# Sharing decoded weight chunks between two batches, and attention that begins 22 slots behind

## The chip, the core and the metric

The kernel runs on one core of one Trainium2 chip. The metric is the device time of one execution in microseconds (us). The core has five engines with a queue each: TensorE (PE in the rows; PEld is its loading of weights), VectorE (DVE), ScalarE (ACT), GpSimd (POOL) and SyncE (SP), which here issues the DMAs. They run side by side and wait for each other through semaphores.

## What is computed

One transformer layer over 16 batches of 256 tokens of width 256: a normalisation, then attention with 16 heads and a window, and beside it a feed-forward part whose three weight matrices come as 4-bit codes with a scale for each block of 32. Both results are added to x.

```python
xn = _layernorm(x, axis=-1)
# attention: B, S, D = 16, 256, 256; H = 16 heads of 16
q = xn @ Wq
kv_latent = xn @ Wkv                  # 64 wide
k, v = kv_latent @ Wk, kv_latent @ Wv
scores = where(mask, q k^T / 4, min)  # causal, a window of 128 and the first 16 tokens
attn_out = (softmax(scores) @ v) @ Wo
# feed-forward, MLP_DIM = 2048
Wg, Wu, Wd = dequant_nvfp4(...)       # LUT[4-bit code] * scale of its block of 32
gate, up = xn @ Wg.T, xn @ Wu.T
gelu = tanh(0.79788 * (gate + 0.044715 * gate ** 3)) * gate * 0.5 + gate * 0.5
out = x + attn_out + (gelu * up) @ Wd.T
```

## The kernel before

Each float32 product is made of float16 pieces: a value is split into hi and lo (ScalarE makes hi, VectorE or GpSimd lo), and a product takes three matmuls (hi hi, lo hi, hi lo). Weights are decoded once, in 8 chunks of 256 hidden units, and stay in w_hi and w_lo.

The order of the work is written by hand. The feed-forward part of a batch is cut into 16 steps of 128 hidden units, and there is one *slot* for each step: 256 slots and six to run out. Every engine has a function slot(n) with the instructions of that slot, in order. In slot n TensorE runs `gate_up(n)` (12 matmuls of 256 columns into one of the two banks gu) and `down(n - 2)` (6 matmuls, summed over a batch in the bank acc). Between them the step goes through ScalarE (`squares`), VectorE (`polynomial`, called poly(n) here, line 723), ScalarE (`tanhs`), VectorE (`twice_gelu`, line 729, and `gated`, line 737) and the split into i_hi and i_lo. In slot n VectorE does gelu and gate of step n - 1 and then poly(n); gate_up(n) waits for the gate of n - 2.

Attention is laid beside it. START[h] is the slot in which head h begins, `heads_of(n)` the heads of slot n. A head is `scores` (2 matmuls), two `maximum` on VectorE (line 716), two exponentials on ScalarE, the split of the probabilities (p_pieces), and a DMA that transposes a pair of heads (pT). After each fourth head `attend` runs 24 small matmuls into o_ps; after the last of a batch come `spread_sums`, the normalisation, and `project` (two times six matmuls into r_ps). START begins at slot 5 (LAG) and places one head in each slot, two in the ten slots of TWICE: five early ones, by which attention draws level with the feed-forward part, and five from 241 on, by which it ends early. The last head stands in slot 250.

The rows for the heads of batch b + 1 are made while batch b runs, at fixed steps i of its 16 slots (three later in batch 0): transposing tokens at i = 1, `latent` at 3, `queries` in two halves at 5 and 6, `keys` at 7, `values` at 13; the matching pieces on ScalarE and VectorE follow, and SP stores and loads the rows through device memory at i = 8 to 11. The projections of the batch before stand at i = 9 and 10, attends at i = 0, 4, 8 and 12.

In batch 0 the chunks are decoded just ahead of their use: slots 2c - 4 and 2c - 3 hold the decoding of chunk c on VectorE (`shifted`, moved, two instructions; `valued`, value; `scaled`, wf), ScalarE makes w_hi and GpSimd w_lo (`weights_lo`), and gate_up uses a chunk from slot 2c on. Ahead of slot 0 stand chunk 0 and 1 and all of batch 0's projections. The attention weights of q, kv, k and v are split there as well.

The listing below has the functions that the change touches, with the line numbers of the profile.

## Time and profile before

| | us |
|---|---|
| median of 3 runs | 771.54 (770.39 to 771.63) |
| the profiled execution | 771.75 |
| its span, first to last instruction | 769.9 |
| first instruction to poly(0) | 32.61 |
| slots 0 to 21, poly(0) to poly(22) | 87.89 |
| slots 22 to 248 | 625.24 |
| poly(249) to the end | 24.21 |

The span is what the trace covers. A slot is measured from one poly to the next, that is from one start of VectorE's line 723 to the next. Busy times of TensorE are modelled and overlap, so its work is better read from the starts of successive matmuls. The mean granted clock of TensorE over the span is 0.978 of full speed.

### The profile page before, as it was taken

What the parts mean: (1) busy time and instruction counts of PE and PEld (TensorE: products, weight loads), DVE (VectorE), ACT (ScalarE), POOL (GpSimd) and SP (SyncE); (2) the same over time, 40 slices, a digit from 0 to 9 for tenths busy, and PEclk for the clock granted to TensorE, in tenths of its full rate; (3) what the DMA queues carried; (4) which work ended last, traced back from release to release, by engine and by line L of the source; (5) the groups of instructions that cost most, each with busy time, mean ns of one, the idle gap of its engine ahead of it and who ended that gap; (6) DMA issues with size and microseconds to landing.
All of it is one profiled execution on the core that took longest, in us unless ns stands there. A gap on an engine that the chain in (4) does not pass through costs nothing.

```text
span 769.9 us, 21614 instructions
## 1 busy us (share of the span) xinstructions
PE 706.3 (92%) x7392; PEld 588.4 (76%) x7392; DVE 642.1 (83%) x2325; ACT 608.3 (79%) x1952; POOL 487.6 (63%) x612
## 2 busy tenths in 40 slices
PE   2476789899999999999999999999999999999877
PEld 1354567788888888888888888888888878888666
DVE  4898787888888888888888888888888888888876
ACT  5256788787888888888888888888888888888882
POOL 3188776665667666666667666666667666666663
PEclk9678899999999999999999999999999999999999
DMA  6741485659576776859676775868676685858543
GB/s 180 209 151 22 106 175 128 142 112 193 104 170 127 126 156 101 183 111 192 106 170 126 133 150 95 188 111 192 104 176 121 129 149 102 187 97 193 97 76 69
DMA packets 247537, 105.07 MB, mean 136 GB/s; under 512 B 203780, under 2 KB 241156, under 8 KB 247428
## 3 DMA queue, kind: packets, MB, share of 16 engines
q1 hardware_dynamic: 247148, 102.92, 65.1%
q8 instruction: 58, 0.95, 0.5%
q10 hardware_dynamic: 280, 0.79, 0.4%
q14 instruction: 51, 0.42, 0.2%
HBM read 32.37 MB, written 20.97 MB: 69 GB/s over the span
## 4 chain that ended last, share of the span: by engine, by line
DVE 42%; ACT 24%; issue 15%; PE 7%; DMA 5%; POOL 4%; SPq 2%; DVEq 0%; ACTq 0%; POOLq 0%
DVE chain L729 11%; ACT chain L509 11%; DVE chain L723 10%; ACT probs L491 8%; DVE inter L737 6%; DVE i_hi L744 4%; DMA pT<-p_pieces 4%; PE gu L833 3%; ACT chain L504 3%; DVE nmax L716 2%; DVE probs L716 2%; PE acc L833 2%; POOL i_lo L356 2%; DMA sc<-scales 1%; DVE moved L591 1%
## 5 line engine op out<-in xcount | busy, mean ns | idle before, releaser
L356 POOL TENSOR_TENSOR i_lo<-inter,i_hi 128x256 f16<-128x256 f32 x256 | 178.6, 698 | 243.5 <-DVE i_hi L744 224.5
L833 PE MATMUL gu<-xT_hi,w_hi 128*128 128x256 f16 x1024 | 282.9, 276 | 13.8 <-POOL w_lo L333 7.8
L491 ACT ACTIVATE probs<-probs,nmax 128x128 f32<-128x128 f32 (+1 forms) x512 | 229.5, 448 | 73.6 <-DVE nmax L716 73.2
L833 PE MATMUL gu<-xT_lo,w_hi 128*128 128x256 f16 x1024 | 282.6, 276 | 0.0
L833 PE MATMUL gu<-xT_hi,w_lo 128*128 128x256 f16 x1024 | 282.5, 276 | 0.0
L363 POOL TENSOR_TENSOR p_pieces<-probs,p_pieces 128x384 f16<-128x384 f32 x256 | 237.1, 926 | 10.7 <-ACT p_pieces L430 10.7
L716 DVE CUSTOM_DVE_ANT_0 probs<-sc_ps,mask 128x128 f32<-128x128 f32 (+1 forms) x512 | 178.6, 350 | 10.4 <-PE sc_ps L833 6.7
L729 DVE SCALAR_TENSOR_TENSOR chain<-chain,gu 128x256 f32<-128x256 f32 x256 | 107.6, 421 | 59.6 <-ACT chain L509 58.1
L833 PE MATMUL acc<-w_hi,i_hi 128*128 128x256 f16 x512 | 141.3, 276 | 9.8 <-POOL i_lo L356 9.0
L509 ACT ACTIVATE chain<-chain 128x256 f32<-128x256 f32 x256 | 106.5, 416 | 44.9 <-DVE chain L723 36.5
L833 PE MATMUL acc<-w_lo,i_hi 128*128 128x256 f16 x512 | 140.7, 275 | 0.0
L833 PE MATMUL acc<-w_hi,i_lo 128*128 128x256 f16 x512 | 140.7, 275 | 0.0
L430 ACT ACTIVATE p_pieces<-probs 128x384 f16<-128x384 f32 x256 | 130.9, 511 | 3.8 <-DMA pT<-p_pieces 2.9
L723 DVE SCALAR_TENSOR_TENSOR chain<-chain,gu 128x256 f32<-128x256 f32 x256 | 106.8, 417 | 27.3 <-ACT chain L504 26.4
L833 PEld LDWEIGHTS gu<-xT_hi,w_hi 128*128 128x128 f16 x1024 | 101.3, 99 | 31.2 <-issue 9.2
L833 PEld LDWEIGHTS gu<-xT_hi,w_lo 128*128 128x128 f16 x1024 | 101.5, 99 | 12.9
L833 PEld LDWEIGHTS gu<-xT_lo,w_hi 128*128 128x128 f16 x1024 | 101.5, 99 | 12.3
L737 DVE SCALAR_TENSOR_TENSOR inter<-chain,gu 128x256 f32<-128x256 f32 x256 | 106.6, 416 | 1.5 <-DVE chain L729 0.5
L504 ACT ACTIVATE chain<-gu 128x256 f32<-128x256 f32 x256 | 92.9, 363 | 11.1 <-PE gu L833 11.0
L833 PE MATMUL sc_ps<-k_stack,q_stack 128*128 128x128 f16 (+1 forms) x512 | 85.5, 249 | 16.7 <-DVE nmax L716 16.6
L491 ACT ACTIVATION_READ_ACCUMULATOR probs<-probs,nmax 128x1 f32 x512 | 95.8, 187 | 0.0
L744 DVE CAST i_hi<-inter 128x256 f16<-128x256 f32 x240 | 78.2, 326 | 10.8
(79 smaller groups left out, 909.7 us busy)
## 6 DMA issues: line engine op xcount, KB each, us to landing
q_rows<-q_pieces SPq DMA_DIRECT2D x16, 512.0 KB, 3.5
k_rows<-k_pieces SPq DMA_DIRECT2D x32, 256.0 KB, 3.5
q_stack<-q_rows SPq DMA_DIRECT2D x16, 512.0 KB, 5.2
k_stack<-k_rows SPq DMA_DIRECT2D x32, 256.0 KB, 5.6
x_in<-x SPq DMA_DIRECT2D x16, 256.0 KB, 3.4
x_res<-x SPq DMA_DIRECT2D x16, 256.0 KB, 3.2
out<-o_sb SPq DMA_DIRECT2D x15, 256.0 KB, 3.6
pk<-packed SPq DMA_DIRECT2D x7, 384.0 KB
```

Source lines behind the costliest of these rows:

```text
L356: nc.gpsimd.tensor_tensor(i_lo[:, n % 4, :], inter[:, n % 2, :], i_hi[:, n % 4, :], ALU.subtract).then_inc(i_split, 1)
L363: nc.gpsimd.tensor_tensor(pair[:, 3 * P:], probs[:, h % 4, :], pair[:, 0:3 * P], ALU.subtract).then_inc(p_split, 1)
L430: nc.scalar.activation(dst, src, ACT.Copy, scale=scale).then_inc(done, 1)
L491: op = nc.scalar.activation(probs[:, h % 4, c0:c1], probs[:, h % 4, c0:c1], ACT.Exp, bias=nmax[:, h % 2, t:t + 1], scale=-1.0, accum_out=r ...
L504: nc.scalar.activation(chain[:, n % 2, :], gu[n % 2][:, 0:S], ACT.Square, scale=GELU_CUBE ** 0.5 * MLP_DOWN).then_inc(sq_done, 1)
L509: nc.scalar.activation(chain[:, n % 2, :], chain[:, n % 2, :], ACT.Tanh, scale=GELU_SLOPE * MLP_DOWN).then_inc(th_done, 1)
L716: nc.vector.tensor_tensor_reduce(out=probs[:, h % 4, c0:c1], in0=sc_ps[:, c0:c1], in1=mask[:, c0:c1], scale=-1.0 / HD ** 0.5, scalar=3e38, ...
L723: nc.vector.scalar_tensor_tensor(out=chain[:, n % 2, :], in0=chain[:, n % 2, :], scalar=1.0, in1=gu[n % 2][:, 0:S], op0=ALU.add, op1=ALU.m ...
L729: nc.vector.scalar_tensor_tensor(out=chain[:, n % 2, :], in0=chain[:, n % 2, :], scalar=1.0, in1=gu[n % 2][:, 0:S], op0=ALU.add, op1=ALU.m ...
L737: nc.vector.scalar_tensor_tensor(out=inter[:, n % 2, :], in0=chain[:, n % 2, :], scalar=0.5 * MLP_DOWN * MLP_DOWN, in1=gu[n % 2][:, S:2 * ...
L744: nc.vector.tensor_copy(i_hi[:, n % 4, :], inter[:, n % 2, :]).then_inc(i_hi_done, 1)
L833: op = nc.tensor.matmul(out_, w, m, start=begin and j == 0, stop=end and j == len(terms) - 1, skip_group_check=loose)
```

## The change

For the first 32 slots the steps of batches 0 and 1 alternate in pairs: two slots of batch 0 with a chunk, then two of batch 1 with the same chunk (the table STEP). A chunk is therefore decoded every four slots (shift, value and scaling in one slot each, w_lo in the fourth), and it is decoded some five slots ahead. The output of batch 1's feed-forward part is summed in r_ps, which attention does not need yet.

Attention begins at slot 22 and its 256 heads are spread evenly to slot 248, so that every slot has one head and each seventh to eighth has two: 29 slots, 26, 34, 41, 49 and so on to 244. The rows of batch b are made from LATENT[b] = (its first head's slot) - 13 on, and the tokens are transposed at TOKENS[b]. The tokens have two buffers for loading and three for their transposed pieces, ffn has two. Ahead of slot 0 stand the tokens of two batches, chunk 0 and 1, and no projection; w_lo of chunk 0 is made by VectorE, the clearing of v_pad is moved to GpSimd, and the splits of the attention weights to slots 4 to 6 and 24, 25.

```diff
-LAG, LATE = 5, 3
-TWICE = (17, 21, 25, 29, 33, 241, 243, 245, 247, 249)
+STEP = [(n % 4 // 2, n // 4 * 2 + n % 2) for n in range(2 * STEPS)] + [divmod(n, STEPS) for n in range(2 * STEPS, STEPS * B)]
...
-    return [n for n in range(LAG, STEPS * B) for _ in range(1 + (n in TWICE))][:STEPS * B]
+LAG, END = 22, 248
+START = [round(LAG + h * (END - LAG) / (STEPS * B - 1)) for h in range(STEPS * B)]
+LATENT = [START[STEPS * b] - 13 for b in range(B)]
+def token_slots():
+    slots = [-2, -1]
+    for b in range(2, B):
+        n = {2: 15, 3: 33}.get(b, STEPS * (b - 2) + 9)
+        while any(abs(n - used) < 2 for l in LATENT for used in (l, l + 4)):
+            n += 1
+        slots.append(n)
+    return slots
...
             load_tokens(0)
+            load_tokens(1)
+            load_chunk(1)
+            load_chunk(2)
...
-            load_chunk(1)
-            load_tokens(1)
-            load_chunk(2)
             load_chunk(3)
-            store_queries(0)
-            store_keys(0)
-            load_queries(0)
-            load_keys(0)
...
-                if b == 0 and i % 2 == 0 and 0 < i // 2 and i // 2 + 1 < CHUNKS:
-                    weights_lo(i // 2 + 1)
+                if n % 4 == 3 and n // 4 + 2 < CHUNKS:
+                    weights_lo(n // 4 + 2)
...
-            weights_lo(0)
+            nc.gpsimd.memset(v_pad[:, :, :, :, :, :].rearrange("p c a t h d -> p (c a t h d)").bitcast(F32), 0.0).then_inc(padded, 1)
...
+                sums = r_ps if b == 1 else acc
+                nc.vector.scalar_tensor_tensor(out=ffn[:, b % 2, :], in0=sums[:, :], scalar=MLP_DOWN,
...
-                if b == 0 and i % 2 == 0 and c < CHUNKS:
-                    shifted(c)
-                    valued(c)
-                if b == 0 and i % 2 == 1 and c < CHUNKS:
-                    scaled(c)
+                c = n // 4 + 2
+                if c < CHUNKS:
+                    if n % 4 == 0:
+                        shifted(c)
+                    if n % 4 == 1:
+                        valued(c)
+                    if n % 4 == 2:
+                        scaled(c)
...
-                    if i == 1 + late:
-                        transpose_tokens(b + 1)
-                    if i == 3 + late:
-                        latent(b + 1)
-                    if i in (5 + late, 6 + late):
-                        queries(b + 1, i - 5 - late)
-                    if i == 7 + late:
-                        keys(b + 1)
-                    if i == 13:
-                        values(b + 1)
+                for b in range(B):
+                    if b > 1 and n == TOKENS[b]:
+                        transpose_tokens(b)
+                    if n == LATENT[b]:
+                        latent(b)
+                    if n in (LATENT[b] + 2, LATENT[b] + 3):
+                        queries(b, n - LATENT[b] - 2)
+                    if n == LATENT[b] + 4:
+                        keys(b)
+                    if n == LATENT[b] + 10:
+                        values(b)
```

On VectorE, the first two slots of the kernel before: shift, value and scaling (moved, value, wf) of chunk 2 stand around poly(0) (the first chain row), with the next chunk's shift and value right behind.

```order
L591 TENSOR_SCALAR moved<-pk 128x768 x2
L600 TENSOR_SCALAR value<-moved 128x1536
L622 BN_STATS bn<-x_in 128x6 x2
L723 SCALAR_TENSOR_TENSOR chain<-chain,gu0 128x256
L607 SCALAR_TENSOR_TENSOR wf<-value,sc 128x1536
L729 SCALAR_TENSOR_TENSOR chain<-chain,gu0 128x256
L737 SCALAR_TENSOR_TENSOR inter<-chain,gu0 128x256
L628 BN_AGGR mv<-bn 128x2 x2
L631 TENSOR_SCALAR nm<-mv 128x2
L632 TENSOR_SCALAR ve<-mv 128x2
L723 SCALAR_TENSOR_TENSOR chain<-chain,gu1 128x256
```

The same place of the changed kernel, slots 0 to 2 on VectorE:

```order
L598 TENSOR_SCALAR moved<-pk 128x768 x2
L739 SCALAR_TENSOR_TENSOR chain<-chain,gu0 128x256
L607 TENSOR_SCALAR value<-moved 128x1536
L745 SCALAR_TENSOR_TENSOR chain<-chain,gu0 128x256
L753 SCALAR_TENSOR_TENSOR inter<-chain,gu0 128x256
L739 SCALAR_TENSOR_TENSOR chain<-chain,gu1 128x256
L614 SCALAR_TENSOR_TENSOR wf<-value,sc 128x1536
L745 SCALAR_TENSOR_TENSOR chain<-chain,gu1 128x256
```

The three pieces of a chunk have moved apart, to one slot each, ahead of that slot's gelu.

On TensorE, the second half of the queries in a steady batch of the kernel before (m is the bank of row making, aw the attention weights): it follows down and is followed by the next scores.

```order
L833 MATMUL acc<-w_hi,i_lo 128x256
L833 MATMUL m1<-xT_hi,aw_hi 128x256
L833 MATMUL m1<-xT_lo,aw_hi 128x256
L833 MATMUL m1<-xT_hi,aw_lo 128x256
...
L833 MATMUL sc_ps<-k_stack,q_stack 128x128
L833 MATMUL sc_ps<-k_stack,q_stack 128x256
```

The same half in slot 40 of the changed kernel, on TensorE, with the 24 matmuls of an attend (o_ps) ahead of it:

```order
L845 MATMUL acc<-w_hi,i_lo 128x256
L976 MATMUL o_ps<-pT,v_pad 32x256 x12
L976 MATMUL o_ps<-pT,v_pad 32x128 x12
L845 MATMUL m<-xT_hi,aw_hi 128x256
L845 MATMUL m<-xT_lo,aw_hi 128x256
L845 MATMUL m<-xT_hi,aw_lo 128x256
...
L845 MATMUL sc_ps<-k_stack,q_stack 128x128
L845 MATMUL sc_ps<-k_stack,q_stack 128x256
```

Before, attend and queries stand in slots of their own; now both stand between one down and the next scores.

## Rows read from the trace of the kernel before

**Rows 1.** The page's chain of work that ended last, share by engine

```profile
DVE 42%; ACT 24%; issue 15%; PE 7%; DMA 5%; POOL 4%; SPq 2%; DVEq 0%; ACTq 0%; POOLq 0%
```

**Rows 2.** Busy us (instructions) by stretch; cut at poly 0, 22, 160, 176, 240, 249

```profile
core 0: us, PE busy (x) PEld busy (x) DVE busy (x) ACT busy (x) POOL busy (x), PEclk, DMA share, GB/s
0.00:32.61 32.61, 10.78 (x50) 7.11 (x50) 19.71 (x27) 12.24 (x14) 9.81 (x17) 0.90 0.64 182
32.61:120.50 87.89, 65.56 (x543) 50.40 (x544) 74.38 (x198) 60.29 (x177) 63.87 (x54) 0.84 0.50 119
120.50:500.29 379.79, 373.23 (x4031) 314.87 (x4030) 324.60 (x1258) 319.29 (x1052) 246.12 (x324) 1.00 0.71 142
500.29:543.54 43.25, 42.95 (x464) 36.38 (x463) 37.29 (x144) 36.46 (x121) 28.11 (x38) 1.00 0.69 142
543.54:716.84 173.30, 171.70 (x1851) 145.71 (x1849) 148.35 (x571) 145.83 (x481) 110.84 (x146) 1.00 0.70 140
716.84:745.74 28.90, 22.93 (x242) 18.37 (x240) 22.51 (x90) 24.98 (x86) 19.26 (x25) 1.00 0.60 106
745.74:769.95 24.21, 19.11 (x224) 15.54 (x221) 15.28 (x42) 9.18 (x26) 9.60 (x13) 1.00 0.24 56
```

**Rows 3.** Timeline of VectorE (start, us, instruction): poly 176, 177, then 247, 248

```profile
543.54 0.42 DVE L723 SCALAR_TENSOR_TENSOR chain<-chain,gu 128x256 f32<-128x256 f32 x1 [0.19 <-ACT chain L504]
546.15 0.42 DVE L723 SCALAR_TENSOR_TENSOR chain<-chain,gu 128x256 f32<-128x256 f32 x1 [0.21 <-ACT chain L504]
...
738.66 0.42 DVE L723 SCALAR_TENSOR_TENSOR chain<-chain,gu 128x256 f32<-128x256 f32 x1 [0.20 <-ACT chain L504]
742.20 0.42 DVE L723 SCALAR_TENSOR_TENSOR chain<-chain,gu 128x256 f32<-128x256 f32 x1
```

**Rows 4.** Timeline of TensorE, steady state: first matmul of each group, in order

```profile
509.54 0.27 PE L833 MATMUL acc<-w_hi,i_hi 128*128 128x256 f16 x1
...
510.28 0.68 PE L951 MATMUL o_ps<-pT,v_pad 128*32 128x256 f16 x24
510.89 0.34 PE L833 MATMUL sc_ps<-k_stack,q_stack 128*128 128x128 f16 x2
511.07 0.27 PE L833 MATMUL gu<-xT_hi,w_hi 128*128 128x256 f16 x1
...
512.38 0.27 PE L833 MATMUL acc<-w_hi,i_hi 128*128 128x256 f16 x1
...
513.03 0.27 PE L833 MATMUL m<-xT_hi,aw_hi 128*128 128x256 f16 x1
```

**Rows 5.** Start: timeline of VectorE, GpSimd, ScalarE; then groups of 0 to 120.5

```profile
8.87 1.16 DVE L591 TENSOR_SCALAR moved<-pk 128x768 int32<-128x768 int32 x2 [1.70 <-DMA sc<-scales]
10.06 0.96 DVE L600 TENSOR_SCALAR value<-moved 128x1536 uint16<-128x1536 uint16 x1
28.16 3.86 DVE L600 TENSOR_SCALAR value<-moved 128x1536 uint16<-128x1536 uint16 x1
28.12 3.09 POOL L333 TENSOR_TENSOR w_lo<-wf,w_hi 128x1536 f16<-128x1536 f32 x1 [9.87 <-ACT w_hi L430]
26.56 1.48 ACT L430 ACTIVATE w_hi<-wf 128x1536 f16<-128x1536 f32 x1 [0.70 <-DVE wf L607]
L833 PE MATMUL gu<-xT_hi,w_hi 128*128 128x256 f16 x92 | 28.8, 313 | 13.7 <-POOL w_lo L333 7.8 <-DVE inter L737 5.7
L591 DVE TENSOR_SCALAR moved<-pk 128x768 int32<-128x768 int32 x16 | 15.6, 1012 | 8.4 <-DMA sc<-scales 8.4
L607 DVE SCALAR_TENSOR_TENSOR wf<-value,sc 128x1536 f32<-128x1536 f16 x8 | 14.0, 1750 | 0.0
```

**Rows 6.** Two stretches of the start, as in rows 2

```profile
70.22:83.87 13.65, 8.61 (x71) 6.20 (x69) 12.94 (x28) 8.79 (x26) 11.84 (x7) 1.00 0.15 29
83.87:90.70 6.83, 5.14 (x25) 3.71 (x26) 3.30 (x14) 4.79 (x13) 5.19 (x6) 0.50 0.50 127
```

**Rows 7.** VectorE at the end: the last sum of attention

```profile
766.14 0.69 DVE L694 SCALAR_TENSOR_TENSOR ffn<-r_ps,x_res 128x512 f32<-128x512 f32 x1 [1.43 <-PE r_ps L833]
```

More of the change, by code:

```diff
@@ L89, in last_head, with used, last_step @@
     return START[STEPS * b + STEPS - 1]
+def used(slots, n):
+    return sum(s < n for s in slots)
+def last_step(b):
+    return max(n for n in range(STEPS * B) if STEP[n][0] == b)
 def layer(nc, x, wq, wkv, wk, wv, wo, packed, scales, out):
@@ L151, in layer @@
         i_lo = sb("i_lo", [P, 4, S], F16)
-        ffn = sb("ffn", [P, TT * D])
+        ffn = sb("ffn", [P, 2, TT * D])
         o_sb = sb("o_sb", [P, TT * D])
@@ L685, in add_attention @@
                 dve.wait_ge(ffn_done, b + 1)
-                nc.vector.scalar_tensor_tensor(out=o_sb[:, :], in0=r_ps[:, :], scalar=DOWN, in1=ffn[:, :],
+                nc.vector.scalar_tensor_tensor(out=o_sb[:, :], in0=r_ps[:, :], scalar=DOWN, in1=ffn[:, b % 2, :],
                                                op0=ALU.mult, op1=ALU.add).then_inc(out_ready, 1)
@@ L692, in add_attention_first @@
                 dve.wait_ge(res_loaded, 16 * (b + 1))
-                dve.wait_ge(out_ready, b)
-                nc.vector.scalar_tensor_tensor(out=ffn[:, :], in0=r_ps[:, :], scalar=DOWN,
+                dve.wait_ge(out_ready, b - 1)
+                nc.vector.scalar_tensor_tensor(out=ffn[:, b % 2, :], in0=r_ps[:, :], scalar=DOWN,
                                                in1=x_res[:, :, :].rearrange("p t d -> p (t d)"),
@@ L786, in slot @@
-                if n == 0:
-                    stats(1)
-                if n == 1:
-                    moments(1)
+                for b in range(B):
+                    if n == last_head(b) + 1:
+                        reciprocals(b)
+                    if n == last_head(b) + (5 if b == B - 1 else 6):
+                        normed(b)
+                    if b < B - 1 and n == last_head(b) + 12:
+                        add_attention(b)
+                    if b == B - 1 and n == last_head(b) + 8:
+                        add_attention_first(b)
+                    if b > 1:
+                        if n == TOKENS[b] - 4:
+                            stats(b)
+                        if n == TOKENS[b] - 3:
+                            moments(b)
+                        if n == TOKENS[b] + 1:
+                            tokens_lo(b)
+                    if n == LATENT[b] + 1:
+                        latent_lo(b)
+                    if n == LATENT[b] + 4:
+                        queries_lo(b)
+                    if n == LATENT[b] + 5:
+                        keys_lo(b)
+                    if n == LATENT[b] + 12:
+                        values_lo(b)
```

271 lines of the change are left out of this document (121 added, 150 removed).

## The prediction

> **What bounds the kernel now.** I read the chain of waits first, then the stretches of the span, then one slot on VectorE and on TensorE, and last the start. "Slot n" is one unit of the feed-forward part: poly(n) is its first VectorE instruction, so two starts of poly give a slot's length.
>
> The chain [rows 1] puts 42% on VectorE and 24% on ScalarE, and only 7% on TensorE. That is an average. The stretches [rows 2] show three regimes: 32.61 us until poly(0); 87.89 us for slots 0 to 21, with VectorE busy 74.4 us of it; then a steady state at 43.25 us for sixteen slots, in which TensorE has 42.95 us of (overlapping) busy time. A steady slot with one head and no extra takes 2.61 us, a slot with two heads 3.54 us [rows 3]. TensorE in order: six matmuls of down take 0.65 us (512.38 to 513.03), scores 0.18, twelve of gate_up 1.31, and with an attend it is 1.35 us from down's first matmul to the next scores (509.54 to 510.89), so that attend adds 0.70 [rows 4]. Six matmuls of row making, of the same form as down's, are taken at 0.66, four at 0.44, and four transposes at 0.48. So TensorE needs 1.31 + 0.65 + 0.18 = 2.14 us for a plain slot with one head, and more than 2.6 us as soon as an attend or a six-matmul product of row making stands in it (2.84 and 2.80 us). Chain and TensorE are nearly level, and what ends last in a slot is the larger of the two. I make that into a table: the length of a slot is the larger of its chain (2.60 us with one head, 3.54 us with two) and its TensorE work. Counting the instructions of slots 22 to 248 of the kernel before, 220 have one head and 7 have two; the chains are 220 x 2.60 + 7 x 3.54 = 596.8 us, and TensorE's excess over 2.60 us sums to 28.7 us: 625.5 us. The trace has 379.79 + 43.25 + 173.30 + 28.90 = 625.24 us for them [rows 2]. The table holds to 0.1%, and I use it for the changed kernel. (For one steady batch it gives 43.55 against 43.25 us: a little excess is absorbed because TensorE can be slightly ahead.)
>
> **The change, part by part.** The span is cut at poly(0), poly(22) and poly(249).
>
> *Up to poly(0), before 32.61 us.* The projections of batch 0 and the two splits of attention weights leave this stretch, and chunk 1 is requested before the attention weights. In the trace VectorE's shifts stand 8.4 us for scales, 1.70 of it for chunk 0 and 6.7 for chunk 1 [rows 5]. The 6.7 go; late next is VectorE's own queue. From the scales of chunk 0 at 8.87 [rows 5]: shift 1.16, value 0.96, scaling 1.75; the clearing of v_pad has gone to GpSimd, and a VectorE shift or value stands until a running GpSimd instruction ends (value took 3.86 us instead of 0.96 beside w_lo's 3.09 [rows 5]), so I add 1.2 for it: 13.9. Statistics and moments of batch 1 and the first token split, short instructions that I take at 1.9 together: 15.8. w_lo(0) on VectorE, not in the trace: between 0.96 (value, same count) and 3.09 (GpSimd's form); I take 1.7, by the scaling row of the same shape, because it too reads and writes 1536 elements: 17.5. Chunk 1: shift 1.16, value 0.96, a token split of about 0.6, scaling 1.75: 22.0. ScalarE's w_hi(1) stands ahead of squares(0) in its queue: 1.48 [rows 5], then squares, some 0.3: poly(0) at 23.8, between 22 and 26. Chunk 2's value is then not yet made, as it is before; that is 2 us to pay later.
>
> *Slots 0 to 21, before 87.89 us.* The decoding is the same six chunks; sharing a chunk removes none of it. It is spread over twice the slots, one piece in three of four slots. The 19 heads which stand in these slots before go: 17 of them save about 0.6 each (the step from a slot of one head to one of none, 2.60 to 2.0, where 2.0 is TensorE's 1.31 + 0.65), the two in doubled slots 0.94 each (3.54 - 2.60): 12 us. The row making stays as much: batch 0 and 1 instead of 1 and 2. So 87.9 - 12 + 2 = 78. On the other side TensorE waits 7.8 us for w_lo in this stretch [rows 5] and would no longer, since a chunk now has four slots to spare: down to 70. Against that, w_lo of 3.09 us on GpSimd still starts just ahead of the next chunk's shift or value, which waits for it (the 16 shifts average 1012 ns, against 580 for the two of chunk 0 [rows 5]). Walked by rows, four slots cost: shift 1.2, value 1.0, scaling 1.75, four times gelu, gate and poly at 1.1 (three instructions like poly's 0.42 [rows 3], little overlapped), a block by w_lo of 2.2 to 3.1, and some 2 for ScalarE's w_hi ahead of the next squares and for tanh: 12.5 to 13.5; five and a half such groups and some 5 us of row making give 74 to 79. I take 76, nearer to the walk than to 70, since it has the block in it. poly(22) then comes at 100 (94 to 108), 20 us ahead of the 120.50 before.
>
> *Slots 22 to 248, before 625.24 us.* This pays the head start back. 256 heads now stand in 227 slots, so 198 slots have one head and 29 have two (7 before): chains 198 x 2.60 + 29 x 3.54 = 617.5 us, 20.7 more. And the rows of a batch are made at a distance from its first head, no longer at fixed steps of a batch of 16, where attend and projections stood in slots of their own. With the new distances the second half of the queries and the values fall into a slot with an attend in nearly every batch: TensorE needs 2.14 + 0.70 + 0.66 = 3.50 us there, or 3.28 with the values. Counted over the one-head slots: those above 3 us grow from 4 to 41, and the excess over 2.60 us from 28.7 to 46.0 us. The table gives 617.5 + 46.0 = 663.5 us. TensorE is now often plain (64 slots of 2.14, 46 before) and can be ahead a little more, so I take off the 0.3 us a batch that the steady state shows, 16 times, and some more: 657. Low end 646: the excess stays at its old 28.7. High end 672: 0.3 us more at each of 29 doubled slots, whose maxima, exponentials and transposes meet the rows' copies on VectorE and ScalarE.
>
> *The queues beside it.* SP's loads and stores of rows move with the row making and still have five slots until the first scores, as before; tokens' loads are earlier. The new waits (the third buffer of xT, the two of ffn, down of batch 1 in r_ps until slot 36, ahead of the first spread at slot 38) are all met slots earlier; I cost them at nothing, covered by those slots, and at one slot, 2.6 us, if one is not.
>
> *After poly(249), before 24.21 us.* The last head is two slots earlier, so the attention of batch 15 no longer ends last: the wait of 1.43 us for its projection [rows 7] goes, two slots with heads become slots without. 24.2 - 1.4 - 2.0 = 20.8 (20 to 23).
>
> **How the numbers follow.** 100 + 657 + 20.8 = 777.8 us of span. The profiled execution before took 771.75 us, 1.85 more than its span of 769.9, and stands 0.2 above the median of the runs: 779.7 us, slower by 1.0%. The ends together, 94 + 646 + 20 and 108 + 672 + 23, are 762 and 805; they will not all fall on one side.
>
> **Rivals.** *The head start is kept (faster).* For it: chain and TensorE alone need only 617 us in the middle, and TensorE can run ahead in plain slots. If the peaks of 3.3 to 3.5 us are absorbed, the middle is 646 and the start 97: 97 + 646 + 20.5 + 1.85 = 765. It decides where the middle stays below 769.9 - 100 - 20.8 = 649 us. Against it: the steady state absorbs only 0.3 us a batch now. Chance 0.22.
>
> *Gain and loss cancel.* Between 770.0 and 773.1 us, 0.2% either way, about what a measurement of this kernel can tell from no change: 0.10.
>
> *The clock (slower still).* In the start the granted clock is 0.50, the 1.2 GHz level, for 83.87 to 90.70, after 13.65 us in which TensorE was busy 8.61 [rows 6]. In slots without heads it has 1.97 us of work in some 3.4, no denser. At 1.2 GHz a slot takes TensorE 3.93; were that granted for all 22 slots, they would take 86 instead of 76: 790 us. Chance 0.10. Beside it, the Trainium skill ("TensorE: Matmul & The Clock Gate", section "HAM oscillation — how this bites in real kernels") warns that matmul bursts shorter than the waits between them may be throttled again each time; by that page this rival would be the likely case and the time 790. The trace agrees in part: there are low stretches in the start, and from 120.50 on the clock is 1.00 [rows 2].
>
> The forecast, around 780, has the remaining 0.58. That the change does not do what it says is no case of its own: the decode is neither more nor less, and only its place moves. Faster by over 0.2%: 0.22; same: 0.10; slower: 0.68. The range goes from 762, where the lower ends meet and which takes in the first rival, to 796, which takes in the clock rival and goes most of the way to the upper ends.
>
> **What would show it.** poly(22) at 94 to 108 us confirms the first two steps; below 90 means that GpSimd's w_lo does not block as before. The length from poly(22) to poly(249) is the main test: about 657, with slots of 3.3 to 3.6 us where queries or values meet an attend, and about 3.5 where two heads stand. If those slots stay at 2.6 to 2.8, the table fails and the first rival holds. A low clock in the middle, or slots of 5 us and more waiting for row loads or transposes, would be causes that I have left out.

## The result, and the profile after

The changed kernel takes 812.62 us (810.69 to 815.85) against 771.41 us of the kernel before beside it: a ratio of 1.054 (1.051 to 1.058). The forecast was 779.7 us, 762 to 796: slower was right, the size was not. Profiled execution: 810.69 us, span 808.9 us.

Stretches of the changed kernel, columns as in [rows 2], cut at poly 0, 22, 160, 176, 240 and 249; ahead of them the engines' shares of the chain that ended last, as in [rows 1].

```profile
PE 34%; DVE 27%; ACT 17%; issue 11%; POOL 6%; DMA 4%; DVEq 0%; POOLq 0%; ACTq 0%
...
0.00:27.57 27.57, 6.30 (x32) 4.57 (x32) 13.59 (x25) 9.93 (x10) 10.09 (x20) 1.00 0.60 161
27.57:100.50 72.93, 50.70 (x417) 39.88 (x418) 64.36 (x106) 35.35 (x83) 45.73 (x30) 0.95 0.30 86
100.50:522.02 421.52, 386.13 (x4113) 319.56 (x4111) 339.46 (x1314) 349.14 (x1145) 264.09 (x341) 1.00 0.66 140
522.02:572.32 50.30, 46.59 (x506) 38.17 (x505) 39.11 (x153) 40.03 (x132) 29.99 (x40) 1.00 0.69 134
572.32:762.57 190.25, 176.30 (x1915) 147.12 (x1914) 156.04 (x605) 159.25 (x522) 118.62 (x154) 1.00 0.64 134
762.57:787.37 24.80, 23.24 (x259) 18.33 (x258) 19.99 (x77) 19.80 (x65) 15.93 (x20) 1.00 0.53 102
787.37:808.93 21.56, 16.21 (x164) 13.28 (x160) 12.72 (x33) 6.11 (x15) 7.06 (x10) 0.96 0.14 33
```

Against [rows 2]: poly(0) stands at 27.57 us (32.61), poly(22) at 100.50 (120.50), so 20 us are won by then; slots 22 to 248 take 421.52 + 50.30 + 190.25 + 24.80 = 686.87 us (625.24), so 61.6 are lost; the end takes 21.56 (24.21). The sixteen slots from poly(160) on take 50.30 us where they took 43.25. TensorE now leads the chain.

The forecast's table (a slot is as long as the larger of its chain and its TensorE work) gives 663.5 us for slots 22 to 248; the trace has 23.3 more. I took each slot's length from poly to poly, less the table's entry, and sorted the slots by what stands in them, for the changed kernel and for three of the experiments (e1, e2 and e18 below):

| us above the table (slots) | changed | e1, rows 15 ahead | e2, rows 12 ahead | e18, sum |
|---|---|---|---|---|
| attend and half of the queries | +6.6 (14) | -4.3 (5) | -3.1 (12) | -3.1 (12) |
| keys, the slot behind the queries | +9.3 (15) | +4.2 (14) | +5.1 (15) | +5.3 (15) |
| attend and latent or values | -8.0 (20) | (0) | (0) | (0) |
| slots 75 and 174 | +5.7 | +2.5 | +1.9 | -0.1 |
| slots 22 to 26 | +4.9 | +2.4 | +2.4 | +2.2 |
| other doubled slots | +2.8 (22) | +7.2 (26) | +9.0 (23) | +7.4 (23) |
| other slots with one head | +2.0 (149) | +13.5 (175) | +6.9 (170) | +0.3 (170) |
| sum | 23.3 | 25.6 | 22.3 | 12.1 |
| the table itself | 663.5 | 661.8 | 658.4 | 658.4 |

Four places are read from the trace. First queries, attend and keys. VectorE in slots 125 to 127 of the changed kernel (start, us), then a doubled slot without rows, 229:

```profile
416.07 0.41 DVE L739 SCALAR_TENSOR_TENSOR chain<-chain,gu 128x256 f32<-128x256 f32 x1
417.55 0.29 DVE L732 CUSTOM_DVE_ANT_0 probs<-sc_ps,mask 128x128 f32<-128x128 f32 x1 [1.06 <-PE sc_ps L845]
...
418.77 0.68 DVE L684 TENSOR_TENSOR o_norm<-o_ps,spread 128x512 f32<-128x512 f32 x1
419.37 0.68 DVE L619 SCALAR_TENSOR_TENSOR q_pieces<-m,q_pieces 128x512 f16<-128x512 f32 x1
419.97 0.28 DVE L760 CAST i_hi<-inter 128x256 f16<-128x256 f32 x1
420.17 0.41 DVE L739 SCALAR_TENSOR_TENSOR chain<-chain,gu 128x256 f32<-128x256 f32 x1
...
423.20 0.42 DVE L739 SCALAR_TENSOR_TENSOR chain<-chain,gu 128x256 f32<-128x256 f32 x1
...
730.79 0.42 DVE L739 SCALAR_TENSOR_TENSOR chain<-chain,gu 128x256 f32<-128x256 f32 x1 [0.20 <-ACT chain L516]
...
734.33 0.42 DVE L739 SCALAR_TENSOR_TENSOR chain<-chain,gu 128x256 f32<-128x256 f32 x1
```

Slot 125 takes 4.10 us where the table has 3.50, slot 126 takes 3.04. VectorE first waits 1.06 for the scores behind attend and queries, and then the normalised output (0.60 to the next start) and queries_lo (0.60) stand between the gate and the next poly: TensorE's peak and VectorE's pieces add up instead of the larger of them counting. In slot 126, where the table has 2.60, it is ScalarE: the hi pieces of the output and of the keys stand ahead of the exponentials, `squares` behind them, and the poly starts at 423.20, 0.03 us behind the end of `squares`:

```profile
420.94 0.61 ACT L439 ACTIVATE o_hi<-o_norm 128x512 f16<-128x512 f32 x1
421.45 0.58 ACT L439 ACTIVATE k_pieces<-m 128x512 f16<-128x512 f32 x1
...
422.81 0.36 ACT L516 ACTIVATE chain<-gu 128x256 f32<-128x256 f32 x1
```

The doubled slot 229 takes 3.54, as [rows 3] have it; 15 of the 29 doubled slots do so within 0.06, and all 29 average 3.90.

Second, slot 75: SP's queue, ScalarE's wait, and the two polys.

```profile
257.63 0.58 SPq L265 DMA_DIRECT2D q_stack<-q_rows  x1
258.26 0.54 SPq L238 DMA_DIRECT2D x_in<-x  x1
258.90 3.17 SPq L283 DMA_TRANSPOSE pT<-p_pieces  x1
262.17 2.23 SPq L274 DMA_DIRECT2D k_stack<-k_rows  x2
...
267.26 0.52 ACT L439 ACTIVATE p_pieces<-probs 128x384 f16<-128x384 f32 x1 [3.55 <-DMA pT<-p_pieces]
...
263.75 0.42 DVE L739 SCALAR_TENSOR_TENSOR chain<-chain,gu 128x256 f32<-128x256 f32 x1 [0.20 <-ACT chain L516]
269.94 0.41 DVE L739 SCALAR_TENSOR_TENSOR chain<-chain,gu 128x256 f32<-128x256 f32 x1
```

The transpose issued at 258.90, with a token load and row loads around it, frees ScalarE's pieces only at 267.26; the slot takes 6.19 us. Slot 174 (5.85) reads the same.

Third, the start. VectorE and GpSimd ahead of poly(0), then chunk 2's value and w_lo right behind it:

```profile
11.83 1.03 DVE L598 TENSOR_SCALAR moved<-pk 128x768 int32<-128x768 int32 x2 [5.03 <-DMA sc<-scales]
...
23.40 0.69 DVE L619 SCALAR_TENSOR_TENSOR xT_lo<-m,xT_hi 128x512 f16<-128x512 f32 x1 [2.26 <-ACT xT_hi L439]
...
17.75 3.80 POOL L357 TENSOR_SCALAR xn<-x_in,nm,rstd 128x256 f32<-128x256 f32 x2
...
27.91 3.34 DVE L607 TENSOR_SCALAR value<-moved 128x1536 uint16<-128x1536 uint16 x1
27.35 3.09 POOL L343 TENSOR_TENSOR w_lo<-wf,w_hi 128x1536 f16<-128x1536 f32 x1 [5.80 <-ACT w_hi L439]
```

Fourth, slots 22 to 26. Slot 25 takes 5.74 us where the table has 2.80. Its granted clock is 0.70, so it ran in part at the lower level, 1.2 GHz, after two slots at 1.00 in which TensorE was busy 3.37 of 5.84 us. Slots 23 and 24 together, then slot 25, columns as above:

```profile
104.04:109.88 5.84, 3.37 (x29) 2.37 (x26) 4.96 (x16) 5.66 (x20) 5.07 (x4) 1.00 0.00 1
109.88:115.62 5.74, 5.08 (x33) 3.87 (x34) 1.72 (x8) 2.23 (x8) 2.97 (x4) 0.70 0.82 170
```

In e1, e2 and e18 the granted clock of slots 22 to 26 is 1.00, and that row of the ledger has 2.2 to 2.4 us.

### The profile page after: what moved, and what is told of

The parts are those of the page before. It is cut to its first block, busy times and chain, and to the rows that moved or that the text cites. A ratio compares the mean times of both kernels' runs of the same rounds, so it can differ in the third digit from the quotient of the medians.

```text
span 808.9 us, 21701 instructions
## 1 busy us (share of the span) xinstructions
PE 705.5 (87%) x7392; PEld 580.9 (72%) x7392; DVE 645.3 (80%) x2309; ACT 619.6 (77%) x1968; POOL 491.5 (61%) x612
## 4 chain that ended last, share of the span: by engine, by line
PE 34%; DVE 27%; ACT 17%; issue 11%; POOL 6%; DMA 4%; DVEq 0%; POOLq 0%; ACTq 0%
PE gu L845 15%; PE acc L845 8%; ACT probs L503 6%; DVE chain L745 5%; DVE chain L739 5%; ACT chain L521 4%; DMA pT<-p_pieces 4%; PE m L845 3%; DVE probs L732 3%; PE sc_ps L845 3%; PE o_ps L976 3%; DVE inter L753 3%; POOL i_lo L366 2%; ACT chain L516 2%; POOL p_pieces L373 2%
## 5 line engine op out<-in xcount | busy, mean ns | idle before, releaser
L366 POOL TENSOR_TENSOR i_lo<-inter,i_hi 128x256 f16<-128x256 f32 x256 | 181.1, 707 | 264.1 <-DVE i_hi L760 224.6
L373 POOL TENSOR_TENSOR p_pieces<-probs,p_pieces 128x384 f16<-128x384 f32 x256 | 234.1, 915 | 29.6 <-ACT p_pieces L439 29.3
L845 PE MATMUL acc<-w_hi,i_hi 128*128 128x256 f16 x480 | 131.5, 274 | 14.7 <-POOL i_lo L366 12.3
L439 ACT ACTIVATE p_pieces<-probs 128x384 f16<-128x384 f32 x256 | 131.4, 513 | 12.1 <-DMA pT<-p_pieces 9.2
L845 PE MATMUL acc<-w_lo,i_hi 128*128 128x256 f16 x480 | 131.1, 273 | 0.0
L845 PE MATMUL acc<-w_hi,i_lo 128*128 128x256 f16 x480 | 131.0, 273 | 0.0
L845 PEld LDWEIGHTS gu<-xT_lo,w_hi 128*128 128x128 f16 x1024 | 100.7, 98 | 11.6
L845 PEld LDWEIGHTS sc_ps<-k_stack,q_stack 128*128 128x128 f16 x512 | 41.7, 98 | 65.6 <-DVE nmax L732 54.5
```

The lines of the kernel that those rows point to most:

```text
L366: nc.gpsimd.tensor_tensor(i_lo[:, n % 4, :], inter[:, n % 2, :], i_hi[:, n % 4, :], ALU.subtract).then_inc(i_split, 1)
L373: nc.gpsimd.tensor_tensor(pair[:, 3 * P:], probs[:, h % 4, :], pair[:, 0:3 * P], ALU.subtract).then_inc(p_split, 1)
L439: nc.scalar.activation(dst, src, ACT.Copy, scale=scale).then_inc(done, 1)
L845: op = nc.tensor.matmul(out_, w, m, start=begin and j == 0, stop=end and j == len(terms) - 1, skip_group_check=loose)
```

## The experiments

All times are medians; the kernel before beside them took 771.2 to 772.2 us.

**Rows at other distances (e1, e2).** Theory A: row pieces meeting attention's end on ScalarE and VectorE cost the time; theory B: TensorE's work alone.

```diff
-LATENT = [START[STEPS * b] - 13 for b in range(B)]
+LATENT = [START[STEPS * b] - 15 for b in range(B)]    (e1; 12 in e2)
```

> The changed kernel with the rows of each batch begun 15 slots ahead of its first head, and not 13; nothing else is edited. In the changed kernel 14 slots hold an attend and a half of the queries on TensorE; in 12 batches VectorE has the second half's queries_lo in the slot of the normalised attention output, and ScalarE has the output's hi piece in the slot of the keys' hi piece. At 15 slots these are 5, 0 and 0, while the table of TensorE's work barely moves (663.6 to 661.8 us for slots 22 to 248). Theory A (the middle is 30 us over the forecast because row pieces on ScalarE and VectorE stand where attention's own end stands, one slot long after the other) expects the middle 12 to 15 us shorter than the changed kernel's 686.9 us: 672 to 675 us, the whole run 798 to 801 us. Theory B (only TensorE's work in a slot counts) expects 2 us less: the run at 810 to 811 us. Theory C (DMA transposes that wait behind row loads) expects no change, or up to 6 us either way, as the loads move.

> The changed kernel with the rows begun 12 slots ahead. 12 slots hold an attend and a half of the queries on TensorE (14 in the changed kernel), but the two coincidences on VectorE (queries_lo with the normalised output) and ScalarE (hi of output with hi of keys) are 0, not 12. TensorE's table is 658.4 us against 663.6. It separates two causes that the 15-slot kernel removes together. If VectorE's and ScalarE's coincidences cost the time, the run is 10 to 14 us shorter than the changed kernel (about 800 us). If what costs is TensorE's attend ahead of a half of the queries, the run stays within 5 us of it (808 to 812 us).

Measured: e1 815.72 us, e2 803.54 us. In both the queries, attend and keys fall from 15.9 us above the table to about 0 and 2 (the first two rows of the ledger), as A said. But the sum above the table hardly moves: 25.6 and 22.3 us, where the changed kernel has 23.3. In e2 the other doubled slots and the other slots with one head take up 11.1 of the 13.9 us; of the 9.1 us by which its median is shorter, 5.1 are the table's own (663.5 to 658.4), so that some 4 are left for the coincidence. In e1 nothing reaches the time, and A's 798 to 801 us is missed: in 12 batches the final sum of attention (o_sb), both low pieces of the values, and here the statistics too, now stand behind one gate. VectorE in slot 103 of e1:

```profile
352.69 0.42 DVE L739 SCALAR_TENSOR_TENSOR chain<-chain,gu 128x256 f32<-128x256 f32 x1 [0.21 <-ACT chain L516]
...
354.75 0.68 DVE L702 SCALAR_TENSOR_TENSOR o_sb<-r_ps,ffn 128x512 f32<-128x512 f32 x1
355.36 0.75 DVE L619 SCALAR_TENSOR_TENSOR v_pad<-m,v_pad 128x256 f16<-128x256 f32 x2
356.02 0.74 DVE L635 BATCH_NORM_STATS2 bn<-x_in 128x6 f32<-128x256 f32 x2
356.68 0.28 DVE L760 CAST i_hi<-inter 128x256 f16<-128x256 f32 x1
356.87 0.41 DVE L739 SCALAR_TENSOR_TENSOR chain<-chain,gu 128x256 f32<-128x256 f32 x1
```

These 12 slots are 0.6 to 1.8 us above the table each, 11.2 together. The collision is real in its slots, but moving the rows moved the loss, and most of it was not removed.

**The same collision put into the kernel before (e4).** Queries two steps earlier, latent pieces aside: the latent product stands at step 5 and the second half of the queries at step 4, with an attend.

```diff
-if i == 3 + late: latent(b + 1)
-if i in (5 + late, 6 + late): queries(b + 1, i - 5 - late)
+if i == 5 + late: latent(b + 1)
+if i in (3 + late, 4 + late): queries(b + 1, i - 3 - late)
```

> The kernel before with one place changed in every batch: the two halves of the queries at steps 3 and 4 of a batch and the latent product at 5... that is latent and queries trade places, so that an attend and the second half of the queries stand in one slot on TensorE (step 4) and queries_hi, queries_lo stand at step 5 beside the normalised output; no other edit. In that order the latent pieces of a batch are those of the next product made from them (the keys) all the same. By TensorE's table the step takes 3.50 us, 0.7 to 0.9 more, and the step of the queries before is relieved by some 0.2: 10 us in 15 batches if nothing is absorbed. Theory A (row pieces meeting attention's end on ScalarE and VectorE) expects 15 to 20 us more than the kernel before, 787 to 792 us. Theory B (TensorE alone, part absorbed) expects 0 to 10 us more.

Measured: 779.26 us, a ratio of 1.010 (1.008 to 1.012). A steady batch takes 44.00 us, not 43.25; polys 132 to 134 on VectorE, and its wait for the scores in slot 132:

```profile
427.69 0.42 DVE L723 SCALAR_TENSOR_TENSOR chain<-chain,gu 128x256 f32<-128x256 f32 x1 [0.21 <-ACT chain L504]
428.70 0.29 DVE L716 CUSTOM_DVE_ANT_0 probs<-sc_ps,mask 128x128 f32<-128x128 f32 x1 [0.59 <-PE sc_ps L833]
431.32 0.41 DVE L723 SCALAR_TENSOR_TENSOR chain<-chain,gu 128x256 f32<-128x256 f32 x1
434.33 0.42 DVE L723 SCALAR_TENSOR_TENSOR chain<-chain,gu 128x256 f32<-128x256 f32 x1
```

3.63 and 3.01 us where the steps took 2.72 and 2.90. One fixed coincidence costs 0.75 us a batch: theory B's size, not A's 15 to 20 us. Some 0.5 of that is the table's own, so 0.3 us a batch is left for the coincidence, where the changed kernel has 15.9 us in 12 batches, 1.3 each. The two pieces behind the gate are the same as in slot 125. What differs is the wait for the scores, 0.59 us for 1.06: these 0.47 us are all the difference between 3.63 and 4.10. So in this slot of the fixed rhythm TensorE is further ahead when the pieces meet. (On ScalarE the output's hi piece here meets that of the latent product, 0.36 us, and not that of the keys, 0.58.)

**Other places for the second heads (e3, e6), and tokens in step with rows (e8).** The 27 doubled slots stand early (23 to 65, five at the end), or late (198 to 250).

```diff
-START = [round(LAG + h * (END - LAG) / (STEPS * B - 1)) for h in range(STEPS * B)]
+TWICE = tuple(range(23, 66, 2)) + (241, 243, 245, 247, 249)    (e6: tuple(range(198, 251, 2)))
+START = [n for n in range(LAG, STEPS * B) for _ in range(1 + (n in TWICE))][:STEPS * B]
(e6 too)  TOKENS = [-2, -1] + [LATENT[b - 1] - 2 for b in range(2, B)]; load_residual six slots later from batch 3 on
(e8 = e3 and)  TOKENS = [STEPS * b - 15 if b > 5 else n for b, n in enumerate(token_slots())]
```

> The changed kernel with attention drawing level early: two heads in every second slot from 23 to 65, and again in five slots from 241 on; between them one head per slot, so that rows, attends and projections keep the same distances in every batch, as in the kernel before. 27 doubled slots, not 29; TensorE's table for slots 22 to 248 is 650.8 us against 663.6. Theory A (moving coincidences of row pieces and attention's end) expects the batches after slot 66 to take what one fixed rhythm gives, 43 to 46 us for each sixteen slots, and the run 15 to 25 us shorter than the changed kernel: 788 to 798 us. Theory B (table alone) expects 13 us less: about 800 us. If doubled slots themselves cost more when they stand close (a chain of 3.9 us and more), the gain is under 8 us.

> The changed kernel with one head in each slot from 22 to 197 and the head start paid back late, by two heads in every second slot from 198 to 250 (27 doubled slots). Rows begin 13 slots ahead of a batch's first head, and the tokens two slots ahead of the rows of the batch before, so attends, rows, tokens and loads keep one rhythm of 16 slots as in the kernel before. By the table slots 22 to 248 take 646.5 us (663.5 in the changed kernel). Theory A (what costs in the changed kernel is that its rows, tokens and loads drift against attention) expects 43.3 to 43.8 us for each sixteen slots between 48 and 192, as [rows 2] has them, against about 48 in the changed kernel. Theory D (a doubled slot is the cost, since the second head's scores wait for the first's maxima, wherever it stands) expects that too, and differs in the doubled stretch: with 2.3 us for each second head, as the 22 early ones took, slots 198 to 248 take about 190 us and the run is near 795 us; with the table's 0.94 they take 165 us and the run is near 771 us.

> The kernel with early doubles (label e3_early) with the tokens of batches 6 and later transposed two slots ahead of the rows of the same batch, as in the kernel before, and so loaded at the second slot of a batch and not beside the stores and loads of rows. The early-doubles kernel took 44.3 to 46.2 us for each sixteen slots from 80 on, where ScalarE waited up to 1.7 us for the transposed probabilities in some batches. The DMA theory expects 43.3 us with no such wait, 12 to 18 us less in all: about 800 us. If the tokens' place does not matter the time stays at 815 us. The stretch of early doubles, 124.5 us for 32 slots, should not change.

Measured: e3 815.21, e6 803.22, e8 804.28 us. Stretches, columns as above: e6 (slots 22 to 66 and 128 to 143 with one head each, then 198 to 249 with 26 doubled), e3 (22 to 66 with 22 doubled, then 160 to 175), e8 (the same two):

```profile
100.92:228.11 127.19, 121.33 (x1264) 101.33 (x1262) 104.23 (x391) 106.71 (x349) 80.47 (x102) 0.99 0.65 135
395.02:438.76 43.74, 43.34 (x465) 36.09 (x463) 37.62 (x144) 36.53 (x121) 28.16 (x38) 1.00 0.68 135
588.33:779.59 191.26, 158.80 (x1719) 127.69 (x1718) 140.04 (x570) 156.12 (x526) 116.46 (x147) 0.97 0.65 137
...
100.48:274.26 173.78, 140.07 (x1461) 111.14 (x1459) 121.49 (x494) 139.21 (x467) 104.37 (x130) 0.96 0.67 138
535.44:581.61 46.17, 43.73 (x465) 36.09 (x463) 37.89 (x144) 36.59 (x121) 28.22 (x38) 1.00 0.69 132
...
100.90:274.42 173.52, 139.95 (x1461) 111.20 (x1459) 121.15 (x494) 138.91 (x467) 104.31 (x130) 0.96 0.68 138
529.02:572.77 43.75, 43.44 (x464) 36.14 (x462) 37.98 (x146) 36.45 (x120) 28.20 (x37) 1.00 0.73 140
```

In a fixed rhythm with one head per slot sixteen slots take 43.74 us with attention 22 slots behind, and 43.25 with attention level, in the kernel before. The second heads take it all back: 22 early ones cost 173.78 - 127.19 = 46.6 us, 2.1 each; 26 late ones 191.26 - 52 x 2.73 = 49, 1.9 each, with the rows, attends and projections that come with more heads in a stretch. The table has 25.1 and 28 for them. The granted clock of these two stretches is 0.96 and 0.97, and what that adds is not separated. That sets the price of beginning 22 slots behind: more than the 20 us won. And e8 is 11 us shorter than e3 (46.17 to 43.75 for the sixteen slots). Not all of that is the token loads' place beside the row loads: e8 moves the transposing of the tokens on TensorE too, and the table gives some 4 us for that. The rest, some 7 us, fits the DMA theory.

**Distance alone (e7).** In e6 the distance of the rows is varied batch by batch, no doubled slot near:

```diff
+AHEAD = {3: 14, 4: 15, 5: 16, 6: 17, 7: 18, 9: 12, 10: 11}
+LATENT = [START[STEPS * b] - AHEAD.get(b, 13) for b in range(B)]
```

> The kernel with late doubles (label e6_late) with one thing varied from batch to batch: rows (with their tokens and loads) begin 14, 15, 16, 17, 18, 12 and 11 slots ahead of the first head in batches 3, 4, 5, 6, 7, 9 and 10, and 13 in all others. Each sixteen slots from two ahead of a batch's rows on then measure one distance, without any doubled slot. By TensorE's table alone they take 43.5 us (13), 45.4, 44.0, 45.4, 44.9, 45.3 (14 to 18), 44.9 (12) and 44.5 (11). Theory A (a distance matters by what ScalarE and VectorE have in the same slot) expects some distances 2 us and more above that, and odd distances, in which rows keep their place between the pairs of heads, cheaper than even ones. Theory B expects the table's numbers within 0.5 us.

Measured 807.33 us. Sixteen slots around the rows made 13, 15 and 18 ahead:

```profile
150.40:193.82 43.42, 43.05 (x466) 36.56 (x464) 37.83 (x147) 37.15 (x122) 28.66 (x38) 1.00 0.73 140
232.56:277.37 44.81, 43.90 (x466) 36.26 (x465) 37.81 (x145) 37.09 (x122) 28.04 (x37) 1.00 0.68 138
358.48:402.08 43.60, 43.32 (x465) 36.38 (x465) 36.70 (x138) 36.68 (x121) 26.38 (x35) 1.00 0.70 141
```

The others lie between 44.3 and 45.0 us. At 15 ahead queries_lo meets the normalised output as in the changed kernel: 1.4 us more than at 13, 0.8 above the table. The table is right within 1.0 us but for 18 ahead, where it has 1.7 too many, and odd distances are no cheaper than even ones.

**The DMA queue (e5, e9).** Token loads moved away from the row loads; or three pairs of pieces and twelve transposed heads.

```diff
-if b > 1 and n == max(TOKENS[b - 2], 1): load_tokens(b)
+if b > 1 and n == load_slot(b): load_tokens(b)    (e5: later, until no row load is within 5 slots)
-KEPT = 8 / PAIRS = 2
+KEPT = 12 / PAIRS = 3    (e9)
```

> The changed kernel with the token loads of later batches asked for at other slots, 20, 34, 48, 63, 77, 91 and 176 in place of 15, 33, 43, 58, 73, 89 and 171, so that none is issued beside the loads and stores of rows; nothing else moves. The DMA theory (the slots of 6.19 and 5.85 us, 75 and 174, wait for transposed probabilities that landed 8.3 and 7.6 us after their issue, because token and row loads were issued around them) expects both slots back at about 3 us and the run 5 to 6 us shorter: 806 to 808 us. If the transposes are late for another reason (the row loads alone), nothing changes beyond 1.5 us.

> The changed kernel with more room for the probabilities that wait for their transposing DMA: three pairs of pieces in place of two and twelve transposed heads in place of eight. ScalarE waits 9.2 us in 9 places in the changed kernel for transposes that free the pieces. If that wait ends last the run is 5 to 9 us shorter, 804 to 808 us; if the wait only moves to the attend behind it, it stays within 2 us of 812.6.

Measured: e5 808.00, e9 808.76 us, 4.6 and 3.9 less. In e5 slot 174 falls to 3.57 us but slot 75 only to 5.25; in e9 both are gone (2.72 and 3.57). Both theories hold in sign (e9's forecast was 804 to 808); the loads are part of the delay, too little room makes it a wait.

**What a doubled slot waits for (e10 to e17).** Three single changes to the changed kernel, one of them made to the kernel before too, two measures, and two combinations.

```diff
(e10; e11 is the kernel before with it)  TensorE: gate_up(n), scores(second), down(n - 2)  ->  gate_up(n), down(n - 2), scores(second)
(e12)  e6 with that order and with e9's rooms;  (e16)  e12 with e13's change
(e13)  pieces_hi(second): ScalarE, slot n  ->  VectorE, slot n + 1, behind the gate
(e14)  ScalarE writes the hi piece of each second head once more, into a spare tile
(e15)  the same, for the fourth head behind each second head
(e17)  probs: 4 buffers -> 6
```

> The changed kernel with TensorE's order changed in doubled slots only: the second head's scores stand behind down, and no longer between gate_up and down. The runs so far price a second head at 1.9 to 2.3 us wherever it stands, against 0.94 in the table; in the changed kernel TensorE waits 38.5 us in 54 places for the maxima of the first head, before the second head's scores, and down stands behind that wait. If this wait is what a second head costs above the table, the six matmuls of down (0.65 us) now fill it in each of 29 doubled slots: up to 19 us less, 793 to 802 us. If the price is ScalarE's (exponentials, pieces) or the transposes', it stays within 4 us of 812.6.

> The kernel before with the same one change of order in its ten doubled slots: the second head's scores behind down. If TensorE's wait for the first head's maxima is a second head's price, each doubled slot gives back 0.3 to 0.65 us: 3 to 6 us less, 765 to 768 us, faster than both kernels. If it is not, the time stays at 771 to 772 us.

> The kernel with late doubles (label e6_late, 803.2 us) with both: the second head's scores behind down, and three pairs of pieces and twelve transposed heads. There the 26 second heads of slots 198 to 249 cost 1.89 us each above a slot with one head; TensorE waits 32.4 us for maxima and ScalarE 15.4 us for transposes in that stretch of 191.3 us. If these two waits are the price above the table's 0.94, the stretch falls to 166 to 174 us and the run to 778 to 786 us. If a second head costs ScalarE's own time (each head some 1.7 us of exponentials and pieces on it), the stretch stays above 183 us.

> The changed kernel with one piece of a second head's work moved: the hi piece of its probabilities (0.51 us on ScalarE) is made by VectorE, one slot later, behind that slot's gate. If ScalarE's own queue is what a second head costs above the table, each of the 29 doubled slots gives back 0.3 to 0.5 us: 9 to 15 us less, 798 to 804 us. If VectorE or the chain between them is, the time stays or grows by up to 10 us, since VectorE has some 0.4 us more in the slot behind.

> The changed kernel with one instruction of ScalarE more for each second head: its hi piece of 128x384 is written a second time, to a place that nobody reads (0.51 us, 29 times). If ScalarE's queue is what ends last in a doubled slot, 15 us more: 825 to 830 us. If there is slack on ScalarE there, less than 6 us more.

> The same added instruction as in the run above (label e14_twice_double), for the fourth head behind a second head instead, which stands alone in its slot. It is the measure for the other: if a slot with one head has slack on ScalarE, 0 to 5 us more than the changed kernel, 813 to 818 us; if ScalarE ends last in every slot, 15 us more, as in doubled slots.

> The changed kernel with six buffers for the probabilities in place of four, nothing else. VectorE's maxima wait 9.0 us in all for GpSimd's low pieces of the head four before, 0.57 us of it in each doubled slot without rows. If GpSimd is what ends last there, doubled slots fall from 3.54 to about 3.0 to 3.2 us and the run is 8 to 15 us shorter, 798 to 805 us; if ScalarE and VectorE level behind it, 0 to 4 us shorter.

Measured: e10 815.32, e13 813.67 and e17 812.07 us: none gives anything back, so neither TensorE's order, nor half a microsecond of ScalarE's queue, nor GpSimd's buffers alone holds a doubled slot. e14 takes 816.41 and e15 816.24: half a microsecond of ScalarE's, 29 times, costs some 4 us in the median, in doubled slots as in single ones, little against the 810.69 to 815.85 of the changed kernel's own runs. It is not free where it stands: slot 229's twin in e14 takes 3.95 us, where it took 3.54,

```profile
735.93 0.42 DVE L749 SCALAR_TENSOR_TENSOR chain<-chain,gu 128x256 f32<-128x256 f32 x1 [0.21 <-ACT chain L526]
...
739.88 0.42 DVE L749 SCALAR_TENSOR_TENSOR chain<-chain,gu 128x256 f32<-128x256 f32 x1 [0.45 <-ACT chain L526]
```

the 29 doubled slots grow by 11.6 us, and slots behind them give half of it back. Relieving the same queue (e13) takes only 0.08 off a clean doubled slot (3.46), and there ScalarE waits 0.18 us for VectorE's maxima. So in slot 229 ScalarE's queue ends last, but another limit stands right behind. e12 takes 787.07 us: slots 198 to 249 fall from 191.26 to

```profile
587.61:764.20 176.59, 152.83 (x1723) 127.35 (x1722) 140.44 (x569) 155.92 (x526) 115.99 (x147) 1.00 0.77 148
```

and e6's wait of ScalarE there for transposes, 15.4 us in 13 places, is gone. So where second heads stand close, order and room together take away most of what they cost above the table (21 us, 6.6 left). That it is the room is argued: no run has the room without the order here, e10 found nothing in the order alone, and the granted clock rose from 0.97 to 1.00 with it. e16 makes the hi pieces on VectorE as well; 774 to 779 us was expected if ScalarE's queue were the rest, and it takes 791.01. e11 takes 769.95 us, 0.998 (0.997 to 0.999) of the kernel before, the one kernel here below both, by less than the 3 to 6 us forecast for it; its doubled slots without rows keep 3.54 us, only slot 248, behind one, falls, to 2.96.

**What gave something back, together (e18).** e2's rows, e5's loads, a third pair of pieces and e17's buffers.

> The changed kernel with what gave something back put together: rows 12 slots ahead (9.1 us alone), tokens loaded away from the row loads (4.6 us alone), a third pair of pieces (3.9 us alone, with twelve transposed heads, which are eight here) and six buffers for the probabilities. If they take away different waits they add up, 14 to 18 us without the last: 795 to 799 us, and less by what the six buffers give. If they are the same wait, the run stays at 803 us. Either way it stays above the kernel before, since 29 second heads and the drifting rows are still there.

Measured 795.12 us, 17.5 less than the changed kernel: the parts add up (9.1 + 4.6 + 3.9 = 17.6), which leaves nothing for the six buffers. 5.1 of it are the table's own. The ledger's last column shows where: late transposes are gone, from slots 75 and 174 as from the other single slots. What is left above the table stands in doubled slots and behind the queries.

## Why the prediction was wrong

*Start: right as a sum.* poly(22) came at 100.50 us, forecast 100. Its parts miss in opposite directions. poly(0) is 3.8 later than said and outside its range: the forecast started from scales at 8.87 us [rows 5], but with chunk 1 requested ahead VectorE got them at 11.83 (that the new requests delay them is argued, no run tried it); and batch 1's tokens keep VectorE waiting 2.26 us behind 3.80 us of GpSimd, which the sum did not have. Slots 0 to 21 took 72.9 us, said 76, within 70 to 79. w_lo still blocks: the value beside it, right behind poly(0), took 3.34 us. That poly(22) came as forecast is luck in so far as these misses cancel.

*The clock rival fell.* The granted clock of slots 0 to 21 is 0.95, against 0.84 before [rows 2], though TensorE has less to do there. The Trainium skill ("TensorE: Matmul & The Clock Gate", section "HAM oscillation — how this bites in real kernels") tells of a kernel whose short bursts of matmuls are throttled again in each wait between them. By that this rival was the likely case; over these slots the trace doesn't agree, though single slots such as slot 25 (0.70) had the lower level.

*The end: right.* 21.56 us, said 20.8, within 20 to 23.

*Slots 22 to 248: the step that failed.* It said 657, 646 to 672; the trace has 686.9. What failed is the table outside the rhythm that it was fitted to (its own 663.5 were 23.3 short), and the 6.5 us taken off it. The miss has three main parts.

1. "I take off the 0.3 us a batch ... and some more", 6.5 us. In the ledger something is indeed absorbed, 8.0 us where an attend meets latent or values, but no net gain.
2. "The table holds to 0.1%, and I use it for the changed kernel." It held because the kernel before has one fixed rhythm in which few slots carry much more than one extra, and in part because two errors cancel: its seven doubled slots average 3.85 us, not 3.54, and slots with one head give that back. Taking the larger of chain and TensorE work leaves out the queues of VectorE and ScalarE: with two or three pieces there the length is a sum (slots 125 and 126). Queries, attend and keys stand 15.9 us above the table so, and e2 has 13.9 less there. But e2 has 11.1 more elsewhere, and in a fixed rhythm a like coincidence stands only 0.3 (e4) and 0.8 us (e7, 15 ahead) above the table. So it is shown that one head per slot in a fixed rhythm keeps the table within about 1 us in sixteen slots (e4, e6, e7 but for 18 ahead), and that the changed kernel does not; which queue holds how much of the 15.9 us is read from the trace and not isolated by a run. The plain doubled slot was priced right (3.54), the average one is 3.90.
3. "I cost them at nothing" of the queues. The token loads now stand among the row loads, and slots 75 and 174 cost 5.7 us, with 6.19 and 5.85 us the slots of 5 us and more that the forecast named as its sign for this; e5 and e9 show the mechanism. The Trainium skill ("DMA: Bandwidth & Descriptors", section "Issuing engines are not separate DMA queues") says that DMAs run on the same 16 engines and interleave, whichever engine started them; the transpose of slot 75, which took 8 us among loads, fits that. SP issued all of these, so no run here shows it for other engines' DMAs.

6.5 + 15.9 + 5.7 - 8.0 + 4.9 (slots 22 to 26; 2.2 to 2.4 in the runs with the clock at 1.00 there) + 4.8 (the rest) = 29.8 us. With what e18 gave back the middle is 670.4 us, within the range of that step, and the run 795.1; above its table of 658.4 that is 12.1 us, about half of the 23.3. What stays open is how much each queue costs where a doubled slot or the queries meet other work: e10, e13 and e17 relieved one each without a gain, and no run isolates the wait for the scores.

The kernel before had a warning that the forecast passed over. Its early doubled slots 25, 29 and 33 take 4.05, 4.20 and 4.02 us, with other pieces in the queues; polys 33 and 34 of the kernel before:

```profile
154.20 0.42 DVE L723 SCALAR_TENSOR_TENSOR chain<-chain,gu 128x256 f32<-128x256 f32 x1 [0.20 <-ACT chain L504]
158.22 0.42 DVE L723 SCALAR_TENSOR_TENSOR chain<-chain,gu 128x256 f32<-128x256 f32 x1
```

In slot 33 the feed-forward sum (ffn, 0.69 us) and a token split (xT_lo, 0.68) stand on VectorE. The 3.54 of [rows 3] came from a slot without such pieces.

## What to carry to other kernels

A head start that is paid back in small portions is worth only what it wins less the price of a portion, and that price must be read from a stretch where the other work stands too. A table that takes the larger of two engines per slot holds for the rhythm it was fitted to; when work begins to drift against that rhythm, list for each engine what stands in one slot, and add where two pieces share a queue. Moving one collision can make another (e1), so look at the sum of all slots and not only at those relieved.

## What was not expected of the hardware

A transposing DMA issued among loads landed 8.3 us after its issue (258.90, its source free at 267.26), where the median of the changed kernel's 128 is 3.7. Half a microsecond more on ScalarE in each doubled slot lengthens that slot by 0.40 us, but the run's median by only a third of that, since later slots catch up. And a sparser TensorE (417 matmuls in 72.93 us, before 543 in 87.89) was granted the higher clock for a larger share of the time.
